# Vision tower on one core: gathering the experts' answers through four slots, and the normalization behind it on ScalarE

### What is the reference?

```python
h = _L0_tok_ref(x, ...)
h = h + _L0_attn_ref(_layernorm(h, axis=-1), ...)
h = h + _L0_ffn_ref(_layernorm(h, axis=-1), ...)      # 8 experts, 2 per row
h = h + _L1_attn_ref(_layernorm(h, axis=-1), ...)     # 12 layers
h = h + _L1_ffn_ref(_layernorm(h, axis=-1), ...)

def _layernorm(x, axis=-1, eps=1e-05):
    m = jnp.mean(x, axis=axis, keepdims=True)
    v = jnp.var(x, axis=axis, keepdims=True)
    return (x - m) / jnp.sqrt(v + eps)
```

### Which lines change?

`answer_rows` has four slots instead of two, each with its own semaphore, and POOL's wait is for the second addition of the tile four before. The normalized tile is no longer written by VectorE as (h - mean) * rstd. VectorE makes `shift` = -mean * rstd, one number a row, and ScalarE writes `x2` as rstd * h + shift, between its copy of an earlier transposed tile and its next root.

```diff
--- before.py
+++ after.py
@@ -31,6 +31,7 @@
 MC = HIDDEN // P
 ROWS = 2 * P
 LEAST_TILES = 2
+FETCHED = 4
 V_SLOTS = 3
 SCORE = 1.0 / float(np.sqrt(TOK))
 DEEP, HELD = 3, 4
@@ -1380,16 +1381,18 @@
 
         ident = sb("ident_f", [P, P])
         eps = sb("eps_f", [P, 1])
-        rows_of = sb("answer_rows", [P, 2, TOP, D])
+        rows_of = sb("answer_rows", [P, FETCHED, TOP, D])
         stats = sb("stats_f", [P, 2, 6])
         mean_var = sb("mean_var_f", [P, 2, 2])
         std = sb("std_f", [P, 2])
         rstd = sb("rstd_f", [P, 2])
+        shift = sb("shift_f", [P, 2])
         x2 = sb("x2_tile", [P, 2, D])
         ps_t = ctx.enter_context(nc.psum_tensor("ps_x2_t", [P, 2, 512], F32))
 
         prep_g, passed = sem("f_prep_g"), keep["passed"]
-        gathered = [sem("gathered0"), sem("gathered1")]
+        gathered = [sem(f"gathered{n}") for n in range(FETCHED)]
+        shift_made = sem("f_shift")
         h_steps, std_made, rstd_made, x2_made = sem("f_h_steps"), sem("f_std"), sem("f_rstd"), sem("x2_made")
         turned, state_made = sem("f_turned"), sem("state_made")
         chunk_hi, chunk_split, pads_cleared = sem("f_chunk_hi"), sem("f_chunk_split"), sem("pads_cleared")
@@ -1418,11 +1421,11 @@
             pool.memset(eps[:, :], EPS).then_inc(prep_g, 1)
             for t in range(TILES):
                 rows = min(P, N - t * P)
-                if t >= 2:
-                    pool.wait_ge(h_steps, 4 * t - 6)
+                if t >= FETCHED:
+                    pool.wait_ge(h_steps, 4 * (t - FETCHED) + 2)
                 for k in range(TOP):
-                    pool.indirect_dma_start(rows_of[0:rows, t % 2, k, :], None, answers[0:EXPERT_TILES * ROWS, :],
-                                            bass.IndirectOffsetOnAxis(places[0:rows, k, t:t + 1], 0)).then_inc(gathered[t % 2], 16)
+                    pool.indirect_dma_start(rows_of[0:rows, t % FETCHED, k, :], None, answers[0:EXPERT_TILES * ROWS, :],
+                                            bass.IndirectOffsetOnAxis(places[0:rows, k, t:t + 1], 0)).then_inc(gathered[t % FETCHED], 16)
             ahead.gpsimd(pool)
 
         @block.scalar
@@ -1445,8 +1448,15 @@
                         out = act.activation(half_of(c, HI, m), chunk_of(c)[:, m], ACT.Copy)
                     out.then_inc(chunk_hi, 1)
 
+            def to_x2(t, s):
+                wait_apart(act, shift_made, t + 1, passed)
+                if t >= 2:
+                    act.wait_ge(turned, t - 1)
+                act.activation(x2[:, s, :], residual[:, t, :], ACT.Identity, bias=shift[:, s:s + 1],
+                               scale=rstd[:, s:s + 1]).then_inc(x2_made, 1)
+
             for t in range(TILES + 4):
-                for lag, stage in ((4, to_hi), (3, keep_state), (0, root)):
+                for lag, stage in ((4, to_hi), (3, keep_state), (1, to_x2), (0, root)):
                     if 0 <= t - lag < TILES:
                         stage(t - lag, (t - lag) % 2)
             ahead.scalar(act)
@@ -1455,10 +1465,10 @@
         def _(dve):
             def add_answers(t, s):
                 rows = P if not isinstance(t, int) else min(P, N - t * P)
-                dve.wait_ge(gathered[s], 16 * t + 32 - 16 * s)
+                dve.wait_ge(gathered[t % FETCHED], 16 * TOP * (t // FETCHED + 1))
                 h = residual[0:rows, bass.ds(t, 1), :]
                 for k in range(TOP):
-                    dve.scalar_tensor_tensor(h, rows_of[0:rows, s, k:k + 1, :], weights[0:rows, k, bass.ds(t, 1)], h,
+                    dve.scalar_tensor_tensor(h, rows_of[0:rows, t % FETCHED, k:k + 1, :], weights[0:rows, k, bass.ds(t, 1)], h,
                                              ALU.mult, ALU.add).then_inc(h_steps, 1)
                     wait_apart(dve, h_steps, 4 * t + k + 1, passed)
                 dve.bn_stats(stats[:, s, :], residual[:, bass.ds(t, 1), :]).then_inc(h_steps, 1)
@@ -1467,12 +1477,12 @@
 
             def norm(t, s):
                 dve.wait_ge(std_made, t + 1)
+                if t >= 2:
+                    dve.wait_ge(x2_made, t - 1)
                 dve.reciprocal(rstd[:, s:s + 1], std[:, s:s + 1]).then_inc(rstd_made, 1)
                 dve.wait_ge(rstd_made, t + 1)
-                if not isinstance(t, int) or t >= 2:
-                    dve.wait_ge(turned, t - 1)
-                dve.tensor_scalar(x2[:, s:s + 1, :], residual[:, bass.ds(t, 1), :], mean_var[:, s, 0:1], rstd[:, s:s + 1],
-                                  ALU.subtract, ALU.mult).then_inc(x2_made, 1)
+                dve.scalar_tensor_tensor(shift[:, s:s + 1], mean_var[:, s, 0:1], -1.0, rstd[:, s:s + 1],
+                                         ALU.mult, ALU.mult).then_inc(shift_made, 1)
 
             def to_lo(t, s):
                 for c in chunks_ready(t):
```

### What does the profiler show before the change?

One profiled execution on the slowest core, in us unless ns is written; L12 is line 12 of the kernel. 1 busy time (PEld: TensorE's weight loads), 2 busy tenths in 40 slices (PEclk: granted clock), 3 DMA queues, 4 the chain that ended last, 5 costly groups with the idle time before them and its releaser, 6 DMA issues. The chain is left out here.

```text
span 1969.9 us, 69664 instructions
## 1 busy us (share of the span) xinstructions
PE 1764.7 (90%) x29661; PEld 1141.2 (58%) x29662; DVE 1200.9 (61%) x2455; ACT 1108.4 (56%) x2012; POOL 1034.4 (53%) x792
## 2 busy tenths in 40 slices
PE   7799967599999932999999999999999999999967
PEld 6567656487888820455555555555555555555544
DVE  6587745555555467565656656666566565665568
ACT  6576633345444323566666666666666666665444
POOL 5333345200000045677777777777777777777511
PEclk9899955699999965999999999999999999999989
DMA  5395021322222132100000000000000000000001
GB/s 177 113 403 201 2 76 70 132 91 85 85 85 86 45 105 68 36 30 3 30 3 30 3 30 6 27 29 3 30 3 30 3 30 3 30 3 3 3 20 47
DMA packets 45607, 111.09 MB, mean 56 GB/s; under 512 B 6606, under 2 KB 23892, under 8 KB 43286
## 3 DMA queue, kind: packets, MB, share of 16 engines
q1 hardware_dynamic: 40596, 94.24, 13.5%
q0 software_dynamic: 4736, 12.85, 1.9%
q10 hardware_dynamic: 4, 0.00, 0.0%
HBM read 58.37 MB, written 48.69 MB: 54 GB/s over the span
## 5 line engine op out<-in xcount | busy, mean ns | idle before, releaser
L1849 PE MATMUL ps_kv<-layer_w_pair,pair 128*128 128x512 f16 x2304 | 546.1, 380 | 0.0
L1779 DVE SCALAR_TENSOR_TENSOR kv<-ps_kv,kv_b 128x512 f32<-128x512 f32 x384 | 265.6, 692 | 380.0 <-PE ps_kv L1849 363.5
L1676 POOL TENSOR_TENSOR kv_pair<-kv,kv_pair 128x1024 f16<-128x1024 f32 x192 | 409.7, 2134 | 136.5 <-ACT kv_pair L1717 136.5
L1849 PEld LDWEIGHTS ps_kv<-layer_w_pair,pair 128*128 128x128 f16 x2304 | 209.4, 98 | 227.0 <-issue 0.6
L1717 ACT ACTIVATE kv_pair<-kv 128x1024 f16<-128x1024 f32 x192 | 200.9, 1047 | 128.7 <-DVE kv L1779 128.7
L1687 POOL TENSOR_TENSOR outer_pair<-outer,outer_pair 128x1024 f16<-128x1024 f32 x96 | 204.8, 2134 | 128.1 <-ACT outer_pair L1747 128.1
L1747 ACT ACTIVATE outer_pair<-outer 128x1024 f16<-128x1024 f32 x96 | 101.5, 1057 | 229.2 <-DVE outer L1798 229.2
L137 PE MATMUL ps_q_or_x<-pair,layer_w_pair 128*128 128x392 f16 x1152 | 213.6, 334 | 7.2 <-PEq L1374 7.2
L137 PE MATMUL ps_q_or_x<-y_pair,layer_w_pair 128*128 128x392 f16 x1152 | 208.7, 331 | 1.2 <-DVE state L1806 1.2
L1414 POOL MEMSET ident_f<- 128x128 f32 x1 | 0.2, 204 | 341.1 <-POOLq L1186 341.1
L137 PEld LDWEIGHTS ps_q_or_x<-pair,layer_w_pair 128*128 128x128 f16 x1152 | 111.1, 97 | 102.5 <-DVE layer_w_pair L1553 7.6
(11 more groups left out here) (271 smaller groups left out, 2913.1 us busy)
## 6 DMA issues: line engine op xcount, KB each, us to landing
queue<-zeros SPq DMA_DIRECT2D x53, 512.0 KB, 5.8
patches<-in_patches_dram SPq DMA_DIRECT2D x25, 384.0 KB, 3.1
layer_w_raw<-in_qkv_w_dram SPq DMA_DIRECT2D x12, 768.0 KB, 4.2
expert_w_raw<-in_in_w_dram SPq DMA_DIRECT2D x8, 1024.0 KB, 4.9
expert_w_raw<-in_out_w_dram SPq DMA_DIRECT2D x8, 1024.0 KB, 7.2
x_tile<-queue SPq DMA_DIRECT2D x28, 256.0 KB, 2.7
answers<-y_tile SPq DMA_DIRECT2D x27, 256.0 KB, 2.1
answers<-zeros SPq DMA_DIRECT2D x8, 512.0 KB, 6.2
```

Of the source, the lines that this page charges most:

```text
L1676: pool.tensor_tensor(kv_pair[:, parity, j, LO], kv[:, j], kv_pair[:, parity, j, HI], ALU.subtract).then_inc(kv_split, 1)
L1779: dve.scalar_tensor_tensor(kv[:, j, p % BATCH, :], ps_kv[:, p % 2, :], 1.0 / WS, kv_b[:, s, :], ALU.mult, ALU.add).then_inc(kv_copied, 1)
L1849: mm = pe.matmul(ps_kv[:, p % 2, :], x, w_qkv[:, b, m, D:3 * D], start=(n == 0), stop=(n == len(terms) - 1))
```

### What were the times without the change?

| | before |
|---|---|
| time, median of 3 (lowest to highest) | 1976.21 us (1975.58 to 1980.29) |
| profiled execution: time, span | 1971.68 us, 1969.9 us |
| busy, whole span: PE, DVE, ACT, POOL | 1764.7, 1200.9, 1108.4, 1034.4 us |
| busy in 740 to 750 us: PE, DVE, ACT, POOL | 2.06, 7.82, 2.53, 6.49 us |
| first matmul of the layers (L137, `ps_q_or_x`) | 789.95 us |

### What happened to the run time?

Change in run time: -0.43%.

The change takes 1968.14 us (median of 8 runs, 1963.62 to 1970.6) against 1975.89 us before (median of 8, 1974.0 to 1980.41): a ratio of 0.9957, 95% interval 0.9944 to 0.997. The profiled execution took 1967.32 us, with a span of 1964.6 us. Timed again in a later session beside the kernel before, it gave the same ratio, 0.9957 (0.9943 to 0.9971; 1965.51 against 1973.79 us).

A forecast was written before the change was run, and what follows sets the result against it. The prediction took POOL and VectorE, holding each other up through two slots, to bound the stage, with POOL setting its end after the change. 8.3 us less issue minus 0.5 us at the end gave 7.8 us: 1968.4 us, range 1963.5 to 1973.5.

The forecast's parts named there:

- a term of the sum: Last tile of the stage: a small operation and an Identity with its issue replace VectorE's 443 ns, about 0.5 us longer.
- both conditions: Between experts and layers: with four slots POOL should hardly wait, and VectorE has to keep up; POOL's issue 8.3 us shorter.
- POOL's issue: POOL's 50 gathers between experts and layers: first to last start 8.3 us shorter, some 1.27 us a gather.
- The step from the waiting gathers to gaps of 0.31 us: 17 gathers that wait for VectorE's second addition lose 13.6 us; with gaps of 0.31 us they lose 5.3 us.
- VectorE, forecast to lose 11.1 us of work and get 3.8 us back: VectorE loses 25 tile-wide operations of 443 ns and gains 25 one-column ones of 0.15 us: 7 us less work.
- POOL sets the end of the stage: Between experts and layers: VectorE's 70 us of additions can shrink by more than POOL's 8.3 us, so POOL limits.
- ScalarE, forecast under 1 us a tile, hidden until the last one: ScalarE, idle for most of the stage: Identity of 564 ns behind about 0.35 us of issue, hidden until the last tile.
- Two functions that evict each other's table: ScalarE's Identity and Sqrt: 50 table loads of 1.28 us, time about 2003 us; slower by any cause had chance 0.04.

### Why was the prediction right?

The forecast was 1968.4 us, 7.8 us faster; measured were 1968.14 us, 7.75 us faster, and in a second session 8.28 us faster, with a ratio of 0.9957 both times. The mechanism held, but that the number was met to 0.05 us is luck: the stage was 5.8 us shorter in one trace of the change and 8.1 us in the other, and a term of the sum was 0.8 us off.

**The main cause.** Four slots take away POOL's waits for a free one: the gathers are issued with gaps of 0.30 to 0.31 us throughout, over 62.5 to 65.0 us instead of 71.8 us. The slots alone made the kernel 4.8 us faster (ratio 0.9975, 0.9964 to 0.9986), with VectorE as the limit (its additions took 65.4 us, against 70.4 us before). The ScalarE half alone, with two slots, changed nothing that can be measured (0.9998, 0.9989 to 1.0007), since VectorE then waits for gathered rows instead. Behind four slots it is worth another 3.5 us in the medians (1968.99 against 1965.51 us), because VectorE then keeps up with POOL: its additions take 62.9 or 60.7 us instead of 65.4. The size of this second step is uncertain. The two times come from two sessions, in both of which the kernel before took 1973.8 us, the intervals of the two ratios overlap, and in the traces the stage is 0.9 or 3.2 us shorter than with the slots alone. The forecast had both conditions, POOL freed and VectorE able to keep up, but did not price the halves.

**POOL's issue, forecast 8.3 us shorter.** Right in its middle: 6.8 us in one trace of the change, 9.3 us in the other. The step from the waiting gathers to gaps of 0.31 us was right. What it left out is that a gather is not always equally long: mean 1019 ns in the first trace, 970 ns in the second, 988 ns before.

**VectorE, forecast to lose 11.1 us of work and get 3.8 us back.** It got back 4.0 us in 25 operations of 159 ns. "POOL sets the end of the stage" holds by little: with half the gathers left out the additions still took 59.5 us, against 60.7 and 62.9 us with all of them, and in the quicker of the two VectorE hardly waited for gathered rows any more.

**ScalarE, forecast under 1 us a tile, hidden until the last one.** The Identity, which writes the normalized tile, took 599 ns, and for the last tile the forecast of 0.5 us was too small: the end, from the last addition to the first matmul of the layers, grew by 1.3 us, from 10.8 to 12.1 us. The sum counted one Identity with its issue and one small operation against VectorE's 443 ns; by its own terms (0.15 + 0.91 - 0.44) that is 0.6 us rather than 0.5. It overlooked that ScalarE has other work at that point: a chunk and a copy, which VectorE's operation used to run beside, and now also the Identity of the tile before. Putting the root ahead of that Identity left the end at 11.9 us, and the last Identity then started 1.3 us after its `shift` was ready, so it is the queue and not one wait in it. The 0.8 us missed here is within the spread of POOL's issue, and so does not show in the time.

**Two functions that evict each other's table.** The forecast's strongest way to a slower kernel was that the root and the Identity need different function tables on ScalarE and load them in turn, 50 times. There is one load of 1.283 us in the stage, as the forecast expected from the embedding, an earlier stage where the same two functions alternate. The Trainium skill, "ScalarE: Activation LUTs", section "Table sets: the hidden batching unit", says that cheap functions such as identity are in every set; the trace agrees (one load for 25 roots and 25 Identities).

**What stays open.** One trace of the change showed the stage, from the first gather to the first matmul of the layers, at 81.1 us and another at 78.8 us: POOL's gathers and VectorE's operations can fall into two rhythms (more on this below). How often each rhythm occurs in the unprofiled runs is not known; the runs from 1963.62 to 1970.6 us would have room for both. What chooses the rhythm is not shown either. Two traces also differ by up to 2.7 us in when the stage begins (703.1 to 705.8 us), and the time from the first matmul of the layers to the end was 1179.0 to 1180.6 us in six traces and 1183.1 us in the seventh (four slots alone), in code that is the same in all of them, so a change of a few microseconds is better read from the stage's own stretch than from one span.

### What carries over to other kernels?

Where two engines hand tiles to each other through two slots, relieving one of them can bring nothing that is measurable (0.9998 here) and deeper buffers only part (4.8 us), while both together bring about 8; read from the trace who waits for whom, in both directions, before choosing one. Work that moves to an idle engine is free only as long as that engine's queue is not on the path: look at the end of a stage, where its other work stands ahead of the last tile. A gap that looks like a wait but has the length of the engine's own issue gap (0.30 us here) is not one.

### What did the runs show of the hardware?

A gather's time on POOL depends on when it starts beside VectorE. In the traces here an undisturbed gather of 128 rows takes 0.94 to 0.95 us (the first two of a stage a little more). Where an addition, a low part (the subtraction behind the half-precision rounding) or, in the kernel with four slots alone, VectorE's old normalization of a tile has just begun, the gather is longer, and the more so the closer its start lies behind: 1.35 us at 0.03 us and 1.30 us at 0.08 us behind a low part, 1.08 us at 0.15 us behind the old normalization, 1.16 us at 0.14 us, 1.10 us at 0.20 us and 1.04 us at 0.25 us behind an addition. All 81 gathers that were longer in this way, in six traces, ended 0.81 to 0.82 us after that operation of VectorE had ended, as if they stood still until then; with half the gathers left out no gather met such an operation, and none was longer. VectorE's statistics of a row do not do this: a gather 0.12 us behind them takes 0.94 us.

A gather that starts sooner behind the operation is not disturbed: 0.94 to 0.95 us at up to 0.09 us behind an addition and, in the second trace of the change, at 0.02 us behind a low part. VectorE's operation is then the longer one, but only by up to 0.06 us; the pair of low parts takes 1.09 us instead of 1.04 us. The border is sharp: 0.02 us behind a low part the gather took 0.95 us, and 0.03 us behind it 1.35 us. So a few hundredths of a microsecond between the two engines decide which of them loses, and 2.4 us in the stage go with it (81.1 and 78.8 us). In both traces the rhythm, once fallen into, repeats to the end.

The Trainium skill, "SBUF — State Buffer", section "SBUF: two separate sides", describes a port pair that GpSimd and VectorE share as an exclusive lock, where VectorE's operation is in a mode that uses two ports, or has two inputs in SBUF while GpSimd's reads SBUF: whichever starts first has the pair for its whole instruction, and the other blocks. The trace agrees for the gather that comes second, which loses up to 0.4 us and ends a fixed time after VectorE's operation; it does not agree that a gather which comes first holds off VectorE for its whole 0.95 us, since VectorE loses at most 0.06 us there. No run here took the low parts away, so the lock itself is inferred from the starts and ends, not shown.
